# Transposes of U between the two tiles of the next turn's third products, in the node stage of a graph network

## The diff under test

TensorE's function for the third products now takes which tiles of the turn it makes, and the transposes have become a function of their own. TensorE's order is now: first tile's third products of turn g+1, transposes of turn g, second tile's third products of turn g+1, fourth products of turn g. The other engines' programs are unchanged. Where turn g+1 is a single tile (g = 4), or there is none (g = 5), the order is as before.

```diff
--- before.py
+++ after.py
@@ -1754,10 +1754,10 @@
 
         @block.tensor
         def _(eng):
-            def first(g):
+            def first(g, i0, i1):
                 if g >= 2:
                     eng.wait_ge(z_at, turns[g - 2][-1] + 1)
-                for t in turns[g]:
+                for t in turns[g][i0:i1]:
                     s, i = slot(t)
                     eng.wait_ge(in_lo_at, t + 1)
                     for c in range(KC):
@@ -1767,7 +1767,7 @@
                                             stop=(c == KC - 1 and n == 2))
                     mm.then_inc(mm3, 1)
 
-            def second(g):
+            def transposes(g):
                 eng.wait_ge(u_at, g + 1)
                 for t in turns[g]:
                     s, i = slot(t)
@@ -1776,6 +1776,8 @@
                         mm = eng.transpose(pt[:, t % 2, c * P:c * P + NP],
                                            U[:, s, i, c * P:(c + 1) * P], ident[0:NP, 0:NP])
                     mm.then_inc(tp, 1)
+
+            def second(g):
                 for t in turns[g]:
                     eng.wait_ge(ut_lo_at, t + 1)
                     wait(eng, y_a, t - 1)
@@ -1786,10 +1788,13 @@
                                             stop=(c == KC - 1 and n == 2))
                     mm.then_inc(mm4, 1)
 
-            first(0)
+            first(0, 0, 1)
             for g in range(len(turns)):
                 if g + 1 < len(turns):
-                    first(g + 1)
+                    first(g + 1, 0, 1)
+                transposes(g)
+                if g + 1 < len(turns):
+                    first(g + 1, 1, 2)
                 second(g)
 
         @block.scalar
```

## What the kernel has to compute

```python
def mish(x):
    return x * jnp.tanh(jax.nn.softplus(x))
...
u = mish(jnp.concatenate([x, agg], axis=-1) @ W3 + b3)
out = u @ W4 + b4
y = x + out
mu = jnp.mean(y, axis=-1, keepdims=True)
var = jnp.mean(jnp.square(y - mu), axis=-1, keepdims=True)
return (y - mu) * jax.lax.rsqrt(var + LN_EPS) * gamma + beta
```

## Baseline

| | before |
|---|---|
| device time, median of 3 (lowest to highest) | 1481.87 us (1476.69 to 1484.21) |
| profiled execution, time / span | 1477.05 us / 1474.8 us |
| mean granted TensorE clock | 0.981 |
| TensorE matmul busy | 1357.0 us (92%) |
| VectorE busy | 1005.3 us (68%) |
| ScalarE busy | 862.7 us (58%) |
| GpSimd busy | 517.0 us (35%) |

### Its profile

The page is one execution under the profiler, slowest core; times in us unless marked ns, Lnnn a source line. Parts: engine busy times, 40 slices in busy tenths (PEclk is TensorE's granted clock), DMA queues, the critical chain, the costliest instruction groups (busy, mean ns, idle before and its releaser), DMA issues. The chain is left out here.

```text
span 1474.8 us, 23431 instructions
## 1 busy us (share of the span) xinstructions
PE 1357.0 (92%) x7382; PEld 1136.2 (77%) x7382; DVE 1005.3 (68%) x1843; ACT 862.7 (58%) x759; POOL 517.0 (35%) x536
## 2 busy tenths in 40 slices
PE   4888888999999699799999999999999999999894
PEld 2777777777777477578888888888888888888673
DVE  7777777453444765577777777777777777776347
ACT  8200000333333221688888888888888888888562
POOL 2677776130000245533333333333333333324110
PEclk9999999999999799899999999999999999999997
DMA  6677776222222565433333333333323333330402
GB/s 149 180 206 207 206 221 190 72 79 78 73 73 78 179 210 148 118 90 90 89 89 89 91 89 91 89 92 91 92 84 91 93 89 89 89 106 10 107 1 69
DMA packets 69407, 161.34 MB, mean 109 GB/s; under 512 B 13232, under 2 KB 13784, under 8 KB 69356
## 3 DMA queue, kind: packets, MB, share of 16 engines
q0 software_dynamic: 26800, 87.84, 20.9%
q1 hardware_dynamic: 42076, 72.70, 17.4%
q10 hardware_dynamic: 480, 0.18, 0.1%
HBM read 144.21 MB, written 16.45 MB: 109 GB/s over the span
## 5 line engine op out<-in xcount | busy, mean ns | idle before, releaser
L1540 POOL DMA_INDIRECT X<-xa_rows,src_idx x167 | 160.8, 963 | 470.5 <-DVE U L1381 422.6
L1151 PE MATMUL pz<-w_hi,h_hi 128*128 128x512 f32 x668 | 271.5, 406 | 0.0
L1151 PE MATMUL pz<-w_hi,h_lo 128*128 128x512 f32 x668 | 262.3, 393 | 0.0
L1151 PE MATMUL pz<-w_lo,h_hi 128*128 128x512 f32 x668 | 261.5, 391 | 0.0
L455 ACT ACTIVATE wb_hi<-coef 128x512 fp32r<-128x512 f32 x64 | 40.5, 632 | 353.0 <-PEq L512 209.4
L336 PE MATMUL l_ps<-S,rows 128*128 128x128 f32 x1344 | 186.3, 286 | 30.3 <-DMA rows<-h_rows,src_idx 11.1
L336 PEld LDWEIGHTS l_ps<-S,rows 128*128 128x128 f32 x1344 | 163.9, 194 | 52.7 <-issue 39.9
L1381 DVE TENSOR_TENSOR U<-U,X 128x2048 f32<-128x2048 f32 (+1 forms) x83 | 189.0, 2277 | 5.0 <-ACT U L1281 4.8
L330 POOL DMA_INDIRECT rows<-h_rows,src_idx x168 | 162.4, 967 | 58.3 <-PE l_ps L336 30.7
L1158 PEld LDWEIGHTS pg<-one,U 128*128 128x128 f32 x1336 | 166.6, 191 | 10.5 <-issue 0.3
L1388 DVE TENSOR_TENSOR h_lo<-pt,h_hi 128x512 fp32r<-128x512 f32 x167 | 115.1, 689 | 78.5 <-ACT h_hi L1290 58.6
(11 more groups left out here) (191 smaller groups left out, 2332.3 us busy)
## 6 DMA issues: line engine op xcount, KB each, us to landing
coef<-in_bases SPq DMA_DIRECT2D x64, 256.0 KB, 2.7
ea<-in_edge_attr SPq DMA_DIRECT2D x84, 128.0 KB, 2.7
wx<-xb_parts SPq DMA_DIRECT2D x168, 64.0 KB, 1.8
xb_parts<-parts_b SPq DMA_DIRECT2D x10, 448.0 KB
w1ab<-in_w SPq DMA_DIRECT2D x4, 1024.0 KB, 6.7
h_rows<-h SPq DMA_DIRECT2D x8, 448.0 KB
rows<-h_rows,src_idx POOLq DMA_INDIRECT x168, 3.7
dst_b<-in_dst_e SPq DMA_DIRECT2D x42, 64.0 KB, 2.4
```

The costliest lines, as they stand in the source:

```text
L1151: mm = eng.matmul(pz2[:, k % 2, :], part[:, k % 2, c * P:(c + 1) * P], w[:, c, :], start=(n == 0), stop=(n == 3 * KC - 1))
L1540: eng.indirect_dma_start(X[:, s, k * D:(k + 1) * D], None, xa_rows, bass.IndirectOffsetOnAxis(ap=src_idx[:, t:t + 1], axis=0))\
```

## Timing with the edit

The kernel needs nearly the same time, 0.49% more.

The changed kernel takes 1487.68 us (median of 9, 1485.5 to 1490.96) against 1480.23 us before in the same sessions (median of 9, 1476.69 to 1484.21). The ratio is 1.0049, with a 95% interval of 1.0038 to 1.0061: about 7.3 us slower (the medians themselves are 7.45 us apart). That is just inside half a per cent, and the interval reaches beyond it. The profiled execution took 1489.82 us with a span of 1487.6 us.

The account below looks back on a forecast made before the run. It took TensorE, ScalarE and VectorE as one chain in the last stage, the 1.9 us gap staying and transposes coming on top: 3.3 + 2.3 + 1.05 + 1.1 - 3.5 = +4.3 us, so 1486.0 us, 1479.5 to 1491.5.

Parts of the forecast that it names:

- Turn 0, forecast +3.3 us: Last stage, turn 0: U ready 3.4 us after the first tile's products; fourth products move from 1395.8 to about 1399.15.
- Turn 1, forecast +2.3 us: Last stage, turn 1: U comes 1.4 us after the first tile's products; 1.4 + 1.0 - 0.1, +2.3 us.
- Turn 2, forecast +1.05 us for the transposes: Last stage, turn 2: U is early, so only the transposes come on top, +1.05 us.
- Turn 3 and the tail, forecast +1.1 - 3.5 = -2.4 us: Turn 3 hides ut_hi and ut_lo; turn 4's sigmoid starts about 3.8 us sooner: +1.1 for transposes, -3.5 for it.
- a way to 1489: TensorE's 3.4 us stall at turn 0 could drop the clock and bring 1489; slower by over 0.5% got 0.17.
- The rival that the forecast named for a time near 1480: Tail, chained by VectorE's normalising, absorbs the first turns' delays; ends near 1480; no chance of its own given.

## Looking back

### Why the prediction was right in kind, and where its sum fell short

The forecast was a small loss: 1486.0 us, within 1479.5 to 1491.5, with 0.80 on a time within half a per cent of before. It came to 1487.68, against a median before of 1480.23 in the larger set of runs. The ratio 1.0049 lies inside the half per cent, but its interval (1.0038 to 1.0061) reaches across that line, so that call was met with some luck. The forecast loss was 4.3 us, the measured one 7.3 us by the ratio and 7.2 us by the stage, the time from the last stage's first in_hi to the end. The main cause is that ScalarE still stands in a conversion of an input tile (in_hi) that waits for the second tile's third products, ahead of ut_hi; so TensorE still stood still for 1.9 us in front of the fourth products in turns 0, 1 and 2 (in turn 3 it did not), and the transposes moved out of that wait onto TensorE's path. With ut_hi put ahead of that conversion, the changed kernel lost those waits and ran at 1.0001 of the time before (0.9991 to 1.0011), 5.0 us sooner at the last pair's fourth products, though still 2.2 us later there than before; the same order on ScalarE with the old order on TensorE left the stage as it was (94.0 against 94.1 us).

The Trainium skill, "Perfetto Trace Analysis", section "Tensor Engine Instruction (MATMUL, LD_WEIGHTS)", calls ScalarE, VectorE and GpSimd strict FIFOs. The trace agrees: ScalarE idled 5.33 us ahead of in_hi, and for the last 4.0 us of it the next instruction, ut_hi, had its input ready (since 1400.64).

- **Turn 0, forecast +3.3 us.** TensorE would wait 3.4 us for U, and the second tile's products and in_hi would follow. It did wait 3.43 us. With matmuls that nobody reads in place of that wait, the clock held through this block and the order cost 3.3 us there, as forecast. Measured in the changed kernel: +5.1 us, because the transposes took 1.09 instead of 0.65 us and the products behind them 3.95 instead of 2.81, at a granted clock of 0.67, and the stage's first third products, ahead of the change, had taken 0.2 us more.
- **Turn 1, forecast +2.3 us.** A wait for U of 1.4 us and the transposes. The wait measured 1.26 us, the turn +2.35 us; with the changed order in that turn alone it was +2.35 as well, once 0.1 us in the stage's first products is taken off.
- **Turn 2, forecast +1.05 us for the transposes.** Measured +2.4 us: 0.9 for the transposes, and 1.55 because the fourth products of turn 1 took 7.41 instead of 5.86 us at a granted clock of 0.77.
- **Turn 3 and the tail, forecast +1.1 - 3.5 = -2.4 us.** Here the conversion waits for an earlier product, and the move does what it is made for. Measured -2.7 us (+9.9 to +7.2), and with the changed order in turn 3 alone the kernel was faster than before, 0.9986 (0.9976 to 0.9996).
- **The step that fell short** is the sizing of the clock. The forecast named a fall of it behind the wait of 3.4 us in turn 0 as a way to 1489, and left it out of the sum. In the changed kernel two falls cost 1.6 us and 1.55 us; with the 0.2 us in the first products that is 3.35 us. The transposes came 0.15 us and the tail 0.3 us under their terms, which leaves the 2.9 us between forecast and stage.
- **The rival that the forecast named for a time near 1480**, that the tail takes the delays of the first turns back, did not come: with the new order in turn 0 alone a delay of 4.8 us there was still 4.8 us four turns later.

What stays open is when exactly the clock falls. A wait for U of 3.4 us was followed by a fall in each of the three traces that had it with nothing in it. Filled with matmuls, it moved the fall by one block of work and gave 0.6 us back, not the 3.2 us that the two falls had cost. A second fall came in turn 1 in all three traces that had the new order in every turn (in its fourth products, or, with ut_hi put ahead, in its third products), but not when turn 1 or turn 0 alone had it. That several gaps close together bring the fall is argued from these, one trace of each kernel, and not shown: the same instructions at the stage's start ran at the lower level for different lengths from trace to trace, so part of it can be chance.

### What to carry to other kernels

When work is moved ahead on one engine so that another may start on its result, read the other engine's program too: the instruction that stands in front of the consumer there must not wait for the work that was just passed. A transpose that fills a wait is nearly free; moved out of it, it costs its full time unless the wait closes with it. And where the move pays in the late turns but not in the first ones, change the late turns alone. With the new order in turn 3 alone, where U was ready in time and no conversion stood in the way, the kernel was faster than before (0.9986), as no other variant of TensorE's order was. Not run: both orders changed from turn 2 on. In the kernel with both changed everywhere, turns 2 to 4 took 3.8 us back, so an estimate is a stage of about 90 us against 94.1.

### What the runs showed of the hardware

Without any change of the code in front, the start of the last stage lay between 1380.5 and 1387.7 us over eight traces, as much as the whole effect. Timing a late stage from its own first instruction took this out.

The granted clock was not the same for the same instructions: the first 12 matmuls of the stage, behind 5.2 to 5.5 us of idling, took 4.92 to 5.45 us, and the 24 fourth products of turn 4, behind 5.4 to 6.7 us of idling, 7.1 to 8.5 us. Two gaps of 1.26 and 1.91 us left the clock at 1.00 in one kernel and were followed by 0.77 in another. The Trainium skill, "TensorE: Matmul & The Clock Gate", section "Part 1: The HAM clock gate (the "warmup" mystery)", says that the gate follows how busy TensorE has been, and that the number of slow matmuls at a kernel's start differs from run to run of the same kernel. The traces here fit the first in that each fall came behind a wait, and they show the second in mid-kernel: of the stage's first 12 matmuls, 9 ran wholly at the lower level in the trace before and 10 in the trace after.
